# Turning the rows of an expert tile: four TensorE transposes, or a blocked load and one VectorE transpose in 32x32 blocks

### What is the reference?

```python
router_logits = x @ w_router                      # 16 experts, 4 per token
probs = jax.nn.softmax(router_logits, axis=-1)
topk_w, topk_ids = jax.lax.top_k(probs, TOP_K)
topk_w = topk_w / jnp.sum(topk_w, axis=-1, keepdims=True)
combine = jnp.sum(jax.nn.one_hot(topk_ids, E, dtype=x.dtype) * topk_w[..., None], axis=1)
g = jnp.einsum('th,ehf->tef', x, w_gate)          # H 512, F 256
u = jnp.einsum('th,ehf->tef', x, w_up)
act = jax.nn.silu(g) * u
act = act * combine[:, :, None]
moe_out = jnp.einsum('tef,efh->th', act, w_down)
sg = jax.nn.silu(x @ w_sh_gate) * (x @ w_sh_up)   # shared expert, F 1408
shared = sg @ w_sh_down
gate = jax.nn.sigmoid(x @ w_sh_expert_gate)
out = moe_out + gate * shared
```

### What does the change do?

A tile's rows are loaded so that partition 32q+s holds columns 128q to 128q+127 of rows 4s to 4s+3 (four pieces of 512 bytes per partition). VectorE turns the tile with one `transpose`, which turns each 32x32 block by itself, from SBUF into PSUM; TensorE's four transposes per tile are gone. The turned tile has row 4p+k of the width on partition p for chunk k, so the gate and up weights are loaded with `(p k)` in place of `(k p)`, and the token rows come out in blocks, which the reads of the turned tile and the store of the results account for. On VectorE the turn of tile i+2 stands behind the gating of tile i; on ScalarE and VectorE the split of the rows of tile i+2 now stands behind the split of the hidden values of tile i.

```diff
--- before.py
+++ after.py
@@ -117,10 +117,11 @@
                       self.ws[2][cols, :].rearrange("(k p) d -> p k d", p=P)).then_inc(landed, 16)
 
     def load_expert(self, eng, e, landed):
+
         both = self.w_raw[:, 0:2 * self.PIECE].rearrange("p (k c) -> p k c", k=self.KC)
         for i in range(2):
             eng.dma_start(both[:, :, i * self.FE:(i + 1) * self.FE],
-                          self.we[i][e].rearrange("(k p) f -> p k f", p=P)).then_inc(landed, 16)
+                          self.we[i][e].rearrange("(p k) f -> p k f", p=P)).then_inc(landed, 16)
         eng.dma_start(self.w_raw[:, 2 * self.PIECE:].rearrange("p (k d) -> p k d", d=self.D),
                       self.we[2][e].rearrange("(k p) d -> p k d", p=P)).then_inc(landed, 16)
 
@@ -1000,6 +1001,13 @@
         for i in range(NTILE - 3, NTILE):
             one(i, i % 2)
 
+    def turned_rows(j):
+
+        return xt_ps[j].rearrange("p (b c i) -> p c b i", b=4, c=KC)
+
+    def split_rows(j, a):
+        return x_split[j][:, a, :, :].rearrange("p c (b i) -> p c b i", b=4)
+
     def first_two(i):
         return isinstance(i, int) and i < 2
 
@@ -1028,11 +1036,13 @@
             sp.wait_ge(scattered[j], 64 * (B // 4))
 
         def load_rows(i, j):
-            sp.dma_start(x_rows[j][:, :], xs_dram[bass.ds(i * P, P), :]).then_inc(x_loaded[j], 16)
+
+            sp.dma_start(x_rows[j][:, :].rearrange("p (b y) -> p b y", b=4),
+                         xs_dram[bass.ds(i * P, P), :].rearrange("r (q y) -> q r y", q=4)).then_inc(x_loaded[j], 16)
 
         def store_rows(i, j):
             sp.wait_ge(res_done, i + 1)
-            sp.dma_start(res_dram[bass.ds(i * P, P), :], res[j][:, :]).then_inc(res_stored[j], 16)
+            sp.dma_start(res_dram[bass.ds(i * P, P), :].rearrange("(i b) d -> b i d", b=4), res[j][:, :]).then_inc(res_stored[j], 16)
 
         def tile(i, j):
             if not isinstance(i, int) or i + 3 < NTILE:
@@ -1179,7 +1189,7 @@
             act.wait_ge(xt_done, i + 1)
             if not first_two(i):
                 act.wait_ge(gu_done, i - 1)
-            act.activation(x_split[j][:, 0, :, :].rearrange("p k t -> p (k t)"), xt_ps[j], ACT.Copy).then_inc(xhi_done, 1)
+            act.activation(split_rows(j, 0), turned_rows(j), ACT.Copy).then_inc(xhi_done, 1)
 
         def result(i, j):
             act.wait_ge(tile_done, i + 2)
@@ -1197,12 +1207,12 @@
             act.activation(e_th[j], gu_ps[j][:, 0:FE], ACT.Tanh, scale=0.5).then_inc(eth_done, 1)
             if not (isinstance(i, int) and i == 0):
                 result(i - 1, 1 - j)
-            if ahead(i):
-                upper_rows(i + 2, j)
             act.wait_ge(ht_done, i + 1)
             if not first_two(i):
                 act.wait_ge(tile_done, i)
             act.activation(h_rows[j][:, 0, :, :].rearrange("p f t -> p (f t)"), ht_ps[j], ACT.Copy).then_inc(hthi_done, 1)
+            if ahead(i):
+                upper_rows(i + 2, j)
 
         pair = [None]
         for c in early:
@@ -1410,10 +1420,20 @@
                     for b in range(sum(ADDED[:u]), sum(ADDED[:u + 1])):
                         add_rows(b, c.unit(t))
 
+        def turn_rows(i, j):
+            if first_two(i):
+                dve.wait_ge(hid_done, TILES_A)
+            dve.wait_ge(x_loaded[j], 16 * (i // 2) + 16 if isinstance(i, int) else 16 * pair[0] + 32)
+            if not first_two(i):
+                dve.wait_ge(xlo_done, i - 1)
+            dve.transpose(xt_ps[j].rearrange("p (b c i) -> p b c i", b=4, c=KC),
+                          x_rows[j][:, :].rearrange("p (b i c) -> p b c i", b=4, c=KC)).then_inc(xt_done, 1)
+
         def lower_rows(i, j):
             dve.wait_ge(xhi_done, i + 1)
-            dve.tensor_tensor(x_split[j][:, 1, :, :].rearrange("p k t -> p (k t)"), xt_ps[j],
-                              x_split[j][:, 0, :, :].rearrange("p k t -> p (k t)").bitcast(F32), ALU.subtract).then_inc(xlo_done, 1)
+            dve.tensor_tensor(split_rows(j, 1), turned_rows(j), split_rows(j, 0).bitcast(F32), ALU.subtract).then_inc(xlo_done, 1)
+
+        pair = [None]
 
         def tile(i, j):
             dve.wait_ge(eth_done, i + 1)
@@ -1425,17 +1445,28 @@
             dve.scalar_tensor_tensor(out=e_hid[j], in0=e_th[j], scalar=0.5, in1=gu_ps[j][:, FE:2 * FE],
                                      op0=ALU.mult, op1=ALU.mult).then_inc(ehid_done, 1)
             if ahead(i):
-                lower_rows(i + 2, j)
+                turn_rows(i + 2, j)
             dve.wait_ge(hthi_done, i + 1)
             dve.tensor_tensor(h_rows[j][:, 1, :, :].rearrange("p f t -> p (f t)"), ht_ps[j],
                               h_rows[j][:, 0, :, :].rearrange("p f t -> p (f t)").bitcast(F32), ALU.subtract).then_inc(htlo_done, 1)
+            if ahead(i):
+                lower_rows(i + 2, j)
 
         for n, c in enumerate(early):
             chunk(c, early[n - 1] if n else None)
         for i in range(2):
+            turn_rows(i, i)
+        for i in range(2):
             lower_rows(i, i)
         accumulate(early[-1], NT - 1)
-        tiles_in_turn(dve, tile)
+        for i in range(2):
+            tile(i, i)
+        with dve.Fori(1, (NTILE - 3) // 2) as r:
+            for j in range(2):
+                pair[0] = r
+                tile(2 * r + j, j)
+        for i in range(NTILE - 3, NTILE):
+            tile(i, i % 2)
         for n, c in enumerate(late):
             chunk(c, late[n - 1] if n else None)
         accumulate(late[-1], NT - 1)
@@ -1524,33 +1555,25 @@
                 elif before:
                     down(before, NT - 1)
 
-        def turn_rows(i, j):
-            pe.wait_ge(x_loaded[j], 16 * (i // 2) + 16 if isinstance(i, int) else 16 * pair[0] + 32)
             if first_two(i):
                 pe.wait_ge(hid_done, TILES_A)
             else:
-                pe.wait_ge(xlo_done, i - 1)
-            for k in range(KC):
-                mm = pe.transpose(xt_ps[j][:, k * P:(k + 1) * P], x_rows[j][:, k * P:(k + 1) * P], ident[:, :])
-            mm.then_inc(xt_done, 1)
-
...
         def up(i, j, weights, hidden_of=None):
...
                 pe.wait_ge(ehid_done, i - 1)
             n = 0
             for k in range(KC):
@@ -1584,7 +1607,6 @@
                     n += 1
             mm.then_inc(tile_done, 1)
 
-        pair = [None]
         kept = [pe.alloc_register(f"kept{n}") for n in range(3)]
 
         def tile(i, j, at, following):
@@ -1594,8 +1616,6 @@
 
 
             last = isinstance(i, int) and i == NTILE - 1
-            if ahead(i):
-                turn_rows(i + 2, j)
             if last:
                 turn_hidden(i, j)
                 return None, None
@@ -1607,8 +1627,6 @@
         router()
         for n, c in enumerate(early):
             chunk(c, early[n - 1] if n else None)
-        for i in range(2):
-            turn_rows(i, i)
         down(early[-1], NT - 1)
         pe.wait_ge(tables_done, 1)
         pe.sem_inc(tile_done, 1)
@@ -1623,7 +1641,6 @@
         with pe.Fori(1, (NTILE - 3) // 2) as r:
             at, following = kept_values()
             for j in range(2):
-                pair[0] = r
                 at, following = tile(2 * r + j, j, at, following)
             for reg, value in zip(kept, (at, *following)):
                 pe.reg_mov(reg, value)
```

More of the change, by code:

```diff
@@ L1525, in chunk @@
                     down(before, NT - 1)
-        def turn_rows(i, j):
-            pe.wait_ge(x_loaded[j], 16 * (i // 2) + 16 if isinstance(i, int) else 16 * pair[0] + 32)
-            if first_two(i):
-                pe.wait_ge(hid_done, TILES_A)
-            else:
-                pe.wait_ge(xlo_done, i - 1)
-            for k in range(KC):
-                mm = pe.transpose(xt_ps[j][:, k * P:(k + 1) * P], x_rows[j][:, k * P:(k + 1) * P], ident[:, :])
-            mm.then_inc(xt_done, 1)
         def kept_values():
@@ L1552, in up @@
             pe.wait_ge(xlo_done, i + 1)
-            if not first_two(i):
+            if first_two(i):
+                pe.wait_ge(hid_done, TILES_A)
+            else:
                 pe.wait_ge(ehid_done, i - 1)
```

### What did one profiled run look like?

One profiled execution on the slowest core, in us unless ns is written; L12 is line 12 of the kernel. 1 busy time (PEld: TensorE's weight loads), 2 busy tenths in 40 slices (PEclk: granted clock), 3 DMA queues, 4 the chain that ended last, 5 costly groups with the idle time before them and its releaser, 6 DMA issues.

```text
span 1223.8 us, 21535 instructions
## 1 busy us (share of the span) xinstructions
PE 1158.9 (95%) x6020; PEld 776.6 (63%) x6021; DVE 727.2 (59%) x1083; ACT 516.4 (42%) x1056; POOL 608.1 (50%) x603
## 2 busy tenths in 40 slices
PE   1899999999999988999999999999999999999996
PEld 0334334333334345887888887888888878888885
DVE  5788888888888605674444433333333333338877
ACT  1577777777777741111111133333433433421110
POOL 3235554555455244046748245564744745238753
PEclk9999999999999998999999999999999999999998
DMA  9467666666766119944654145446455464433555
GB/s 240 123 178 188 186 197 182 191 182 185 200 182 180 54 36 338 393 162 163 224 172 163 69 155 202 158 165 212 154 198 179 155 214 163 147 96 109 159 171 188
DMA packets 104815, 214.58 MB, mean 175 GB/s; under 512 B 12352, under 2 KB 17472, under 8 KB 104768
## 3 DMA queue, kind: packets, MB, share of 16 engines
q1 hardware_dynamic: 85408, 152.08, 40.6%
q0 software_dynamic: 18016, 61.88, 15.5%
q10 hardware_dynamic: 1344, 0.04, 0.1%
HBM read 117.48 MB, written 91.75 MB: 171 GB/s over the span
## 4 chain that ended last, share of the span: by engine, by line
PE 61%; DVE 1%; issue 0%; DVEq 0%; ACT 0%
PE score_ps L135 19%; PE score_ps L1558 18%; PE d_ps L1508 9%; PE d_ps L1582 9%; PE score_ps L1534 3%; PE d_ps L1572 1%; PE d_ps L1461 1%; DVE y_all L1355 1%; DVE y_all L1343 0%; DVEq L158 0%; PE d_ps L1484 0%; PE score_ps L1470 0%; PE d_ps L1478 0%; DVE hid L1425 0%; DVE th L1420 0%
## 5 line engine op out<-in xcount | busy, mean ns | idle before, releaser
L662 DVE TENSOR_REDUCE maxima<-score_ps 128x2 f32<-128x1024 f32 x256 | 301.5, 1218 | 52.0 <-PE score_ps L754 49.0
L609 ACT ACTIVATE probs<-sb_ps 128x512 f32<-128x512 f32 x512 | 262.9, 600 | 29.0 <-PE sb_ps L781 29.0
L135 PE MATMUL score_ps<-yn_t,w_split 128*128 128x512 f32 x1056 | 251.4, 397 | 3.1 <-POOL w_split L539 3.1
L1558 PE MATMUL score_ps<-w_split,x_split 128*128 x948 | 254.1, 406 | 0.0
L135 PEld LDWEIGHTS score_ps<-yn_t,w_split 128*128 128x128 f32 x1056 | 198.3, 188 | 51.2 <-POOL w_split L539 4.0
L1558 PEld LDWEIGHTS score_ps<-w_split,x_split 128*128 128x128 f32 x948 | 166.7, 189 | 26.2
L1072 POOL CAST w_split<-w_raw 128x1024 fp32r<-128x1024 f32 x63 | 66.1, 1049 | 234.0 <-POOLq L1142 128.8
L1074 POOL TENSOR_TENSOR w_split<-w_raw,w_split 128x1024 fp32r<-128x1024 f32 x63 | 152.0, 2413 | 5.2
L792 PE MATMUL o_ps<-probs,v_t 128*17 128x512 f32 x1024 | 136.5, 605 | 0.0
L1508 PE MATMUL d_ps<-w_split,h_split 128*128 128x512 f32 x528 | 124.4, 391 | 0.0
L1582 PE MATMUL d_ps<-w_split,h_rows 128*128 x474 | 122.4, 394 | 1.7 <-issue 1.7
(11 more groups left out here) (149 smaller groups left out, 1329.7 us busy)
## 6 DMA issues: line engine op xcount, KB each, us to landing
xs_dram<-zero SPq DMA_DIRECT2D x1, 20224.0 KB, 58.6
stage<-xs_dram SPq DMA_DIRECT2D x79, 256.0 KB, 2.7
res_dram<-stage SPq DMA_DIRECT2D x79, 256.0 KB, 2.1
k_dram<-k_hi SPq DMA_DIRECT2D x16, 512.0 KB, 2.8
q_dram<-q_hi SPq DMA_DIRECT2D x16, 512.0 KB, 2.8
w_raw<-in_L_ffn_w_gate_dram POOLq DMA_DIRECT2D x16, 512.0 KB, 4.9
w_raw<-in_L_ffn_w_up_dram POOLq DMA_DIRECT2D x16, 512.0 KB, 6.1
w_raw<-in_L_ffn_w_down_dram POOLq DMA_DIRECT2D x16, 512.0 KB, 6.8
```

What stands on the lines that cost most here:

```text
L135: mm = pe.matmul(dst[i], w[:, k, f * P:(f + 1) * P], self.yn_t[:, b, k, t * self.SPAN:(t + 1) * self.SPAN], start=(n == 0), stop=(n == 3 * ...
L609: act.activation(probs[:, c % 2, head(j)[2], :], sb_ps[:, bank_of_score(HG * c + j), :], ACT.Exp, scale=SCALE).then_inc(exp_done, 1)
L662: dve.tensor_reduce(maxima[q % 2][:, :].rearrange("p (h u) -> p u h", u=8)[:, u, :], sa_ps[:, pair_of_unit(q, g, u), :, :], AX_X, ALU.max) ...
L1558: mm = pe.matmul(gu_ps[j], x_split[j][:, b, k, :], w_split[:, bass.ds(at + (a * 3 * ex.PIECE + k * 2 * FE), 2 * FE)], start=(n == 0), stop ...
```

### How long did it take before?

| | before |
|---|---|
| median of 3 runs | 1225.31 us (1223.55 to 1227.79) |
| profiled execution, time / span | 1225.57 us / 1223.8 us |
| granted TensorE clock, mean | 0.994 of full speed |
| TensorE matmul busy | 1158.9 us, 95% |
| VectorE busy | 727.2 us, 59% |
| ScalarE busy | 516.4 us, 42% |
| GpSimd busy | 608.1 us, 50% |
| load of a tile's rows, 256 KB | x79, 2.7 us to landing (median) |
| store of a tile's results, 256 KB | x79, 2.1 us to landing (median) |

### What was predicted before the run?

TensorE was taken to bound the 79 expert tiles, busy for 95% of the span; removing its transposes saves about 37 us, less a microsecond at the start of the tiles, giving 1189 us, range 1180 to 1204.

### Faster or slower?

New time over old: 1.1791, so slower.

| | before | after |
|---|---|---|
| median (8 runs each) | 1225.24 us (1223.55 to 1227.79) | 1444.74 us (1441.19 to 1447.81) |
| ratio, 95% interval | | 1.1791 (1.1771 to 1.1811) |
| span of the profiled execution | 1223.8 us | 1440.2 us |
| mean granted TensorE clock | 0.994 | 0.939 |
| PE / DVE / ACT / POOL busy | 95 / 59 / 42 / 50% | 83 / 56 / 36 / 42% |

The account below looks back on a forecast made before the run.

Parts of the forecast that it names:

- 512-byte pieces instead of 2 KB ones should still arrive in time.: Load of a tile's rows: asked for about seven microseconds ahead, landing in 2.7, so smaller pieces should not make it late.
- the seven microseconds of lead: Load of a tile's rows: requested about seven microseconds ahead of use, against 2.7 us to land.
- All of TensorE's transposes go, worth 37 us by their 3% of the span on the chain.: TensorE, 79 expert tiles: the four transposes per tile hold 3% of the span, about 37 us, and all of it goes.
- The prediction's other reading: TensorE, one tile: first transpose at 852.23, next tile's first product at 852.58; 0.35 us or more, at least 28 us over 79.
- VectorE turns a tile in 0.69 us.: VectorE: one added pass over 128x512 per tile, put at the 0.69 us of the same-size subtraction; VectorE then works about 2.6 us.
- The prediction's rival: VectorE: block transpose at a quarter of the rate, 2.8 us; some 5.1 us a tile, ending at 1245 us; slower given 0.06.
- the turn fits where it was put: VectorE: the turn fits into 1.72 us of idling before the hidden rows' subtraction, which keeps about a microsecond before the down product.
- GpSimd's weights lag but do not bind.: GpSimd: shortest expert cadence 19.6 us against 17.6 for four quicker tiles; lags 2 us, won back at five-tile experts.
- The way to the other side: VectorE: strongest case for a slower kernel, a 2.8 us block transpose, 4.7 us a tile plus waits, 1245 us; slower 0.06.

### Why was the prediction wrong?

The prediction was 1189 us; the kernel took 1444.7 us, 219.5 us above before. The main cause is that the new load and the new store of each tile run on 4 of the 16 DMA engines, because both have a dimension of 4 outermost in DRAM, and fill them. The changed kernel with the plain load and store of before (another layout and so another result, the same work) took 1204.9 us; with the store plain and the load in 512-byte pieces spread over 16 engines it took 1203.8 us, 241 us below the changed kernel. The kernel before, with nothing changed but an outermost 4 on both transfers, went from 1224.8 to 1342.7 us.

- **"512-byte pieces instead of 2 KB ones should still arrive in time."** This is the step that failed. It counted bytes, sizes of pieces and the seven microseconds of lead, but not over how many engines the access pattern spreads a transfer: the engines' own time for a transfer is missing from it. The pieces are in fact harmless: 1203.8 us with them on 16 engines, against 1204.9 us with pieces of 2 KB. On four engines the sum is another: 512 pieces of 27 ns for the load and 128 of 84 ns for the store, over four, are 3.5 + 2.7 us, and the weights' packets (2.25 under way on average over 16 engines, in a tile of 7.63 us) add 1.1 us: 7.2 us a tile as an estimate. Measured were 7.63 us, against 4.82 before, which over 79 tiles is 222 us, the whole loss. The lead was lost as well: SyncE, which issues both, stood 5.42 us (median) in the issue of a store, where it was 0.35 us before, so the next load was also asked for late. What that adds to the full engines was not separated; in the kernel before put on four engines, where an issue took only 0.6 us, they cost 118 us. The Trainium skill, "DMA: Bandwidth & Descriptors", section "Why a DMA increments its semaphore by 16 and not by 1", takes the number of engines from the outermost dimensions of both patterns; the completion counts of the trace agree (24 fewer for each tile), and the 4 stood in the diff.
- **All of TensorE's transposes go, worth 37 us by their 3% of the span on the chain.** Right in mechanism, too large in size. With the plain transfers put back, the rest of the change made the kernel 22 us faster (1227.1 to 1204.9; by the interval 15 to 24 us), 0.28 us a tile (4.82 to 4.54 us). So even with 16 engines the time would have been 16 us above the forecast of 1189 us, at the upper end of its range. The prediction's other reading, 0.35 us from the first transpose to the next product, 28 us over the tiles, was nearer than the chain. Part of the rest shows as gaps in front of the down products: between 700 and 1040 us the waits of the kernel with plain transfers, and then of the kernel before, have these lines (total us, times, longest). That the transposes had covered such gaps is guessed from the two traces and was not tested.

```profile
PEld d_ps L1604 <- issue: 20.6, 36, 1.1
```

```profile
PEld d_ps L1582 <- issue: 5.8, 10, 0.8
```

- **VectorE turns a tile in 0.69 us.** It took 1.09 us (1.069 to 1.131). The prediction's rival, a block transpose at a quarter of the rate of that subtraction, named the right place to doubt but the wrong size. At 1.09 us VectorE has 3.0 us of work in a tile of 4.5 us. In one tile of the kernel with plain transfers the subtraction of the hidden values, which stands behind the turn, ended at 902.36 and the down product began at 903.98, so the turn fits where it was put.
- **GpSimd's weights lag but do not bind.** This held, though GpSimd's shortest step from expert to expert was 19.1 us (first splits at 857.40 and 876.51 before) and not the 19.6 us of the prediction: with plain transfers no wait of TensorE for a split of weights is among the large ones between 700 and 1040 us. In the changed kernel GpSimd waited 338.6 us for tiles to finish.
- **The way to the other side.** A slower kernel was sought in a slow turn on VectorE (1245 us), not in the transfers, and given 6%. Nothing in the range up to 1204 us allowed for transfers that use fewer engines.

The granted clock of TensorE fell to 0.87 in the stretch of the tiles, a mean of pieces at 2.4 GHz and pieces at 1.2 GHz, where before it was 1.00 (2.4 GHz) throughout; TensorE stood idle there for a third of the time. With plain transfers it was 1.00 there again, so it came with the waits for rows. What it added to the loss was not separated.

### What carries over to other kernels?

When a diff touches the access pattern of a DMA, write down the outermost dimension on both sides before the bytes: here a view that put 4 there confined each transfer to 4 of 16 engines. The sign in a profile is a low mean DMA share while everything waits for DMA, together with fewer packets under 512 bytes. With one of the two transfers left on four engines, time was lost only in the tiles during which the weights' fetch passed through the same engines (about 6.4 us against 4.6), so look for such a second stream too. Cutting the transfer by partitions into several spreads it again but costs one issue each; at 0.3 to 0.6 us an issue, eight in a tile of 4.5 us looked already too many (1267.9 us, against 1203.8 with three), so look for an order that keeps the partitions outermost in one or two issues.

### What did the runs show of the hardware?

- An issue can take longer than the transfer used to: the store's issue on SyncE took 5.42 us at the median and up to 9.68 us, against 0.35 us before. It is not enough that four engines are busy: in the kernel before put on four of them, where the tile took 6.38 us (700.1 to 1198.1), a store's issue took 0.60 us and never over 0.65 us. Long issues of a store came only where the load sent its 512 small pieces to four engines; with the store alone spread, single issues still took up to 5.18 us. Why is not shown.
- The issue of a 64 KB load with three dimensions took 0.57 us, that of a 64 KB store with two dimensions 0.31 us, and those of the plain 256 KB transfers of before 0.34 and 0.35 us; the bytes don't set it.
- Packets of 512 bytes took 27 ns and those of 2 KB 84 ns, so four small ones cost 108 ns of engine time where one large one cost 84: little, while the engines have room.
- VectorE's 32x32 block transpose of 128x512 f32 from SBUF to PSUM took 1.09 us, where a subtraction of the same size took 0.69 us.
